# Second expert layer with one 32x32 array tile per expert, interleaved PSUM writes and paired-word transposes

### What does this kernel compute?

```python
def _L0_ffn_ref(x, Wc, bc, W1, b1, W2, b2):
    b, s, d = x.shape
    g = Wc.shape[1]
    grouped = x.reshape(b, s // g, g, d)
    logits = jnp.einsum('bntd,des->bntes', grouped, Wc) + bc
    tie = jnp.linspace(0.0, 1e-06, g, dtype=x.dtype).reshape(-1, 1, 1)
    logits = logits + tie
    perm = (logits == jnp.max(logits, axis=-3, keepdims=True)).astype(x.dtype)
    permuted = jnp.einsum('bntd,bntes->bnesd', grouped, perm)
    inner = jax.nn.relu(jnp.einsum('bnesd,esdf->bnesf', permuted, W1) + b1)
    result_permuted = jnp.einsum('bnesf,esdf->bnesd', inner, W2) + b2
    result = jnp.einsum('bnesd,bntes->bntd', result_permuted, perm)
    return result.reshape(b, s, d)
x = x + jnp.tanh(g_xattn[0]) * _L0_xattn_ref(_layernorm(x, axis=-1), ctx_1024, ...)
x = x + jnp.tanh(g_ffn[0]) * _L0_ffn_ref(_layernorm(x, axis=-1), L0_ffn_Wc, ...)
```

### What does the change do?

The second expert layer runs in 14 windows (7 blocks of groups, two column halves), one after the other without a loop. Each expert is a matmul of its own with 32 rows and 32 output partitions and 256 columns; 16 of them are a set, over two PSUM banks, with two experts in alternating words. GpSimd's widening is gone. ScalarE copies two banks at a time; VectorE's transposes take and write pairs of words. The sums of a quarter's 128 columns stand apart from the biases, and come up to two windows later. The four PSUM banks of the products hold two sets at a time, and three buffers hold transposed answers. W2 is loaded in 128 transfers, where 32 stood. In the first layer the order of the experts is another, and b1 is loaded in 16 parts.

```diff
-    w1_v = a["L0_ffn_W1"].rearrange("(r g) s (p t) f -> p r (g s) (t f)", r=4, t=DT)
+    w1_v = a["L0_ffn_W1"].rearrange("(k r) s (p t) f -> p r k s (t f)", r=4, t=DT)
...
-                                     w1_v[:, r, bass.ds(k * JB, JB), :]).then_inc(w1_in[par], 16)
+                                     w1_v[:, r, bass.ds(k, 1), :, :].rearrange("p k s x -> p (k s) x")).then_inc(w1_in[par], 16)
...
-                    b1_v = a["L0_ffn_b1"].rearrange("(r g) s f -> r f (g s)", r=4)
+                    b1_v = a["L0_ffn_b1"].rearrange("(k r) s f -> r s f k", r=4)
                     for r in range(4):
-                        sp.dma_start(b1[r * F:(r + 1) * F, :], b1_v[r]).then_inc(b1_in, 16)
+                        for s in range(JB):
+                            sp.dma_start(b1[r * F:(r + 1) * F, s::JB], b1_v[r, s]).then_inc(b1_in, 16)
...
-                    src = ps[:, 4 + t % 4, 0:P // 2].bitcast(F16).rearrange("p (r k j) -> p r k j", r=4, j=JB)
-                    dst = perm[:, t, :].rearrange("p (k r j) -> p r k j", r=4, j=JB)
-                    dve.tensor_copy(dst, src).then_inc(perm_copied, 1)
+                    src = ps[:, 4 + t % 4, 0:P // 2].bitcast(F16)
+                    dve.tensor_copy(perm[:, t, :], src).then_inc(perm_copied, 1)
...
-    JG = 4
     QW = C // 4
     HW = C // 2
     YT = QW // 32
-    FQ = NJ // JG
-    RING = 4
-    TILES = TB // P
-    PAIRS = TILES // 2
-    w2_v = a["L0_ffn_W2"].rearrange("(r g) s (q y t) f -> r q y (g s) (t f)", r=4, q=4, t=YT)
+    WINS = 2 * NBLK
+    SETS = 8
+    UNITS = 3
+    PAIRS = TB // P // 2
+    w2_v = a["L0_ffn_W2"].rearrange("(k r) s (q y t) f -> r q y k s (t f)", r=4, q=4, t=YT)
     x2_v = scratch["x2"].rearrange("b q d -> (b q) d")
     out_v = out.rearrange("b q d -> (b q) d")
     hid_v = scratch["hidden"].rearrange("j p n -> p j n")
             return es.enter_context(nc.semaphore(name))
 
         w2T = sb("w2T", [P, NJ, C])
-        answers = sb("answers", [P, 2, GB, HW])
-
-        w2_raw = answers[:, :, :, :].rearrange("p h n d -> p (h n d)").rearrange("p (q j t f) -> p q j t f", q=4, j=NJ, t=YT)
-        stage = sb("stage", [P, 2, NJ, QW])
-        hid = sb("hid", [P, NJ, GB])
-        wide = sb("hidden_wide", [P, NJ, 4, GB])
+        stage = sb("stage", [P, 2, HW, 32])
+        answers = sb("answers", [P, UNITS, GB // 2, QW, 2])
+
+        w2_raw = [answers[:, u, :, :, :].rearrange("p a d b -> p (a d b)") for u in range(UNITS)]
+        w2_raw.append(stage[:, 1, 0:QW, :].rearrange("p d j -> p (d j)"))
+        w2_raw = [v.rearrange("p (k s t f) -> p k s t f", s=4, t=YT, f=F) for v in w2_raw]
+        w2T_v = w2T[:, :, :].rearrange("p (k s) d -> p k s d", s=4)
+        hid = sb("hid", [P, 2, NJ, GB])
         choices = sb("choices", [P, TB], F16)
-        permR = sb("permR", [P, TB], F32R)
+        permR = sb("permR", [P, 2, TB], F32R)
...
+        W2_ORDER = [(0, 0), (1, 0), (0, 1), (1, 1), (2, 0), (3, 0), (2, 1), (3, 1)]
...
-                def load_w2(q, half):
+                def load_w2(n):
+                    q, e = W2_ORDER[n]
                     for r in range(4):
-                        js = slice(half * NJ // 2, (half + 1) * NJ // 2)
-                        sp.dma_start(w2_raw[r * 32:(r + 1) * 32, q, js, :, :].rearrange("y j t f -> y j (t f)"),
-                                     w2_v[r, q, :, js, :]).then_inc(w2_in[2 * q + half], 16)
+                        for k in range(e, NJ // 4, 2):
+                            sp.dma_start(w2_raw[q][r * 32:(r + 1) * 32, k, :, :, :].rearrange("y s t f -> y s (t f)"),
+                                         w2_v[r, q, :, k, :, :]).then_inc(w2_in[n], 16)
 
...
+                for w in range(WINS):
+                    k = w // 2
+                    if w % 2 == 0 and k + 1 < NBLK:
+                        if k >= 1:
+                            sp.wait_ge(down, SETS * w)
+                        load_hidden(k + 1)
+                        sp.wait_ge(perm_cast, k + 1)
+                        load_choices(k + 1)
                     for i in range(PAIRS):
-                        sp.wait_ge(added, ev(pair(k, h, i), 1))
-                        sp.dma_start(rows(out_v, k, h, i), x2[:, i, :, :]).then_inc(x2_out[i], 16)
-                        i2, h2, k2 = (i + 2, h, k) if i + 2 < PAIRS else (i + 2 - PAIRS, 1 - h, k + h)
-                        if known(k2) and k2 >= NBLK:
-                            continue
-                        if not (known(k) and k2 == 0 and h2 == 0):
-
-                            sp.wait_ge(x2_out[i2], 16 * (2 * k2 + h2))
-                        elif i2 == PAIRS - 1:
-                            sp.wait_ge(b2_low, 1)
-                        load_x2(k2, h2, i2)
...
-            @block.gpsimd
-            def _(pool):
-                make_masks(nc, pool, pieces, masks)
-                pool.wait_ge(masks, 3)
-
-                def one(k):
-                    if not parts(k)[0]:
-                        return
-                    pool.wait_ge(hid_in, 16 * ev(k, 1))
-                    for g in range(FQ):
-                        if not (known(k) and k == 0):
-
-                            pool.wait_ge(down, ev(k - 1, 4 * FQ, 3 * FQ + g))
-                        at = slice(g * JG, (g + 1) * JG)
-                        pool.tensor_tensor(wide[:, at, :, :], hid[:, at, :].unsqueeze(2).broadcast_to([P, JG, 4, GB]),
-                                           pieces[:, :].unsqueeze(1).unsqueeze(3).broadcast_to([P, JG, 4, GB]), ALU.mult).then_inc(wide_made, 1)
-
-                blocks(pool, one)
+                        sp.wait_ge(added, PAIRS * w + i + 1)
+                        sp.dma_start(rows(out_v, w, i), x2[:, i, :, :]).then_inc(x2_out[i], 16)
+                    if w + 1 < WINS:
+                        for i in range(PAIRS):
+                            sp.wait_ge(x2_out[i], 16 * (w + 1))
+                            load_x2(w + 1, i)
+                for i in range(PAIRS):
+                    sp.wait_ge(x2_out[i], 16 * WINS)
 
...
-                def one(k):
-                    here, _ = parts(k)
-                    if not here:
-                        return
-                    for q in range(4):
-                        for g in range(FQ):
-                            act.wait_ge(down, ev(k, 4 * FQ, q * FQ + g))
-                            if g == 0 and not (known(k) and k == 0 and q < 2):
-
-                                act.wait_ge(turned, ev(k, 4, q - 2) if q >= 2 else ev(k - 1, 4, q + 2))
-                            act.activation(stage[:, q % 2, g * JG:(g + 1) * JG, :], ps[:, g % RING, :].rearrange("p (j d) -> p j d", j=JG),
-                                           ACT.Copy).then_inc(staged, 1)
-                        if q == 1:
-
-                            act.wait_ge(choices_in, 16 * ev(k, 1))
-                            if not (known(k) and k == 0):
-                                act.wait_ge(summed, ev(pair(k - 1, 1, PAIRS - 1), 1))
-                            act.activation(permR[:, :], choices[:, :], ACT.Copy).then_inc(perm_cast, 1)
-
-                blocks(act, one)
+                def cast(k):
+                    act.wait_ge(choices_in, 16 * (k + 1))
+                    if k >= 2:
+                        act.wait_ge(summed, PAIRS * 2 * (k - 1))
+                    act.activation(permR[:, k % 2, :], choices[:, :], ACT.Copy).then_inc(perm_cast, 1)
+
+                cast(0)
+                for w in range(WINS):
+                    for n in range(SETS):
+                        e, sp2, rp = n // 4, n // 2 % 2, n % 2
+                        act.wait_ge(down, SETS * w + n + 1)
+                        if n == 0 and w == 1:
+                            act.wait_ge(w2_turned, 8)
+                        if n == 0 and w >= 2:
+                            act.wait_ge(turned, 2 * (w - 1))
+                        dst = stage[:, w % 2, :, :].rearrange("p d (e r c s) -> p e c r d s", e=2, r=4, c=2)
+                        act.activation(dst[:, e, sp2, 2 * rp:2 * rp + 2, :, :],
+                                       ps[:, 2 * rp:2 * rp + 2, :].rearrange("p b (d s) -> p b d s", s=2),
+                                       ACT.Copy).then_inc(staged, 1)
+                    if w % 2 == 1 and w // 2 + 1 < NBLK:
+                        cast(w // 2 + 1)
 
             @block.vector
             def _(dve):
-                def turn_w2(q):
-                    for half in range(2):
-                        js = slice(half * NJ // 2, (half + 1) * NJ // 2)
-                        dve.wait_ge(w2_in[2 * q + half], 64)
-                        dve.transpose(w2T[:, js, q * QW:(q + 1) * QW].rearrange("p j (y t) -> p j t y", t=YT),
-                                      w2_raw[:, q, js, :, :]).then_inc(w2_turned, 1)
-
-                turn_w2(0)
+                def turn_w2(n):
+                    q, e = W2_ORDER[n]
+                    dve.wait_ge(w2_in[n], 16 * 16)
+                    for k in range(e, NJ // 4, 2):
```

(251 more changed lines are left out.)

12 lines of the change are left out of this document (1 added, 11 removed).

### What did one profiled run look like?

One profiled execution on the slowest core, in us unless ns is written; L12 is line 12 of the kernel. 1 busy time (PEld: TensorE's weight loads), 2 busy tenths in 40 slices (PEclk: granted clock), 3 DMA queues, 4 the chain that ended last, 5 costly groups with the idle time before them and its releaser, 6 DMA issues. The chain is left out here.

```text
span 1970.2 us, 42752 instructions
## 1 busy us (share of the span) xinstructions
PE 1836.2 (93%) x16576; PEld 1625.4 (82%) x16576; DVE 1271.6 (65%) x2088; ACT 736.1 (37%) x1459; POOL 507.3 (26%) x545
## 2 busy tenths in 40 slices
PE   8999999999999999999999999994798858999997
PEld 6889999999999999999999989983677656777775
DVE  4666666666766666676666666743243378777776
ACT  2333433343434343443344333421243422343342
POOL 0242223322332233222422242313143011111110
PEclk9999999999999999999999999996899979999998
DMA  5122322232123222322222122107822292333333
GB/s 187 51 75 94 107 70 68 89 106 79 68 85 105 84 68 81 104 89 68 78 101 96 68 74 96 64 19 205 225 65 65 63 208 68 89 105 94 103 95 116
DMA packets 173460, 185.98 MB, mean 94 GB/s; under 512 B 42656, under 2 KB 137376, under 8 KB 169248
## 3 DMA queue, kind: packets, MB, share of 16 engines
q1 hardware_dynamic: 173376, 184.74, 31.2%
HBM read 135.16 MB, written 49.55 MB: 94 GB/s over the span
## 5 line engine op out<-in xcount | busy, mean ns | idle before, releaser
L479 POOL TENSOR_TENSOR ctxL<-ctx_raw,ctxH 125x512 fp32r<-125x512 f32 x192 | 253.5, 1355 | 36.6 <-ACT ctxH L567 36.6
L1340 DVE STREAM_TRANSPOSE answers<-stage 128x4096 f32<-128x4096 f32 x28 | 230.1, 8329 | 17.7 <-ACT stage L1304 17.6
L1385 PE MATMUL ps_down<-w2T,hidden_wide 128*128 128x128 f32 x1792 | 211.8, 282 | 30.7 <-DVE w2T L1321 21.3
L1385 PEld LDWEIGHTS ps_down<-w2T,hidden_wide 128*128 128x128 f32 x1792 | 208.6, 197 | 36.8 <-DVE w2T L1321 23.9
L727 PE MATMUL ps<-probsTL,ctxH 125*128 125x224 f32 x768 | 216.4, 282 | 0.0
L1304 ACT ACTIVATE stage<-ps_down 128x512 f32<-128x512 f32 x224 | 132.2, 597 | 213.6 <-PE ps_down L1385 199.1
L729 PE MATMUL ps<-probsTH,ctxH 125*128 125x224 f32 x768 | 210.8, 274 | 0.0
L728 PE MATMUL ps<-probsTH,ctxL 125*128 125x224 f32 x768 | 210.1, 274 | 0.0
L495 ACT ACTIVATE probs<-ps,exp_shift 128x750 f32<-128x750 f32 x64 | 56.7, 886 | 403.8 <-DVE exp_shift L600 403.8
L472 POOL TENSOR_TENSOR x<-x,out_bias_row 128x512 f32<-128x512 f32 x64 | 81.2, 1290 | 452.1 <-DMA x<-in_x 444.0
L727 PE MATMUL ps<-ctxTL,atH 128*96 128x376 f32 (+1 forms) x512 | 172.6, 337 | 0.9 <-DVE x L637 0.9
(11 more groups left out here) (140 smaller groups left out, 4150.2 us busy)
## 6 DMA issues: line engine op xcount, KB each, us to landing
ctx_raw<-in_ctx SPq DMA_DIRECT2D x32, 1500.0 KB
x_pairs<-x_scratch SPq DMA_DIRECT2D x56, 256.0 KB, 3.4
out<-x_pairs SPq DMA_DIRECT2D x56, 256.0 KB, 2.5
tok<-halves_scratch SPq DMA_DIRECT2D x3, 3584.0 KB, 28.8
xn<-in_x SPq DMA_DIRECT2D x32, 256.0 KB, 3.2
x<-in_x SPq DMA_DIRECT2D x32, 256.0 KB, 4.3
x_scratch<-x SPq DMA_DIRECT2D x32, 256.0 KB, 2.0
halves_scratch<-token_halves SPq DMA_DIRECT2D x32, 256.0 KB, 2.9
```

Of the source, the lines that this page charges most:

```text
L479: pool.tensor_tensor(ctxL[:, c, :], ctx_raw[1 - par][:, c, :], ctxH[:, c, :].bitcast(F32), ALU.subtract).then_inc(ctx_low, 1)
L1340: dve.transpose(answers[:, q // 2, :, at].rearrange("p n d -> p d n"), stage[:, q % 2, :, :].rearrange("p j d -> p d j")).then_inc(turned, 1)
L1385: mm = pe.matmul(ps[:, g % RING, i * QW:(i + 1) * QW], wide[:, j, :, :].rearrange("p r n -> p (r n)"), w2T[:, j, q * QW:(q + 1) * QW], sta ...
```

### What were the times without the change?

| what | value |
|---|---|
| time, median of 3 (lowest to highest) | 1969.33 us (1968.81 to 1974.33) |
| span of the profiled execution | 1970.2 us |
| PE busy in the span | 1836.2 us (93%) |
| DVE busy in the span | 1271.6 us (65%) |
| ACT busy in the span | 736.1 us (37%) |
| POOL busy in the span | 507.3 us (26%) |
| PE busy from 1700 to 1750 us (in the second expert layer) | 46.19 of 50 us |
| DVE busy from 1700 to 1750 us | 38.77 of 50 us |
| ACT busy from 1700 to 1750 us | 20.51 of 50 us |

### Did it help?

Change in run time: -4.7%.

| | median us (lowest to highest) | ratio, 95% interval |
|---|---|---|
| before | 1969.62 (1968.81 to 1974.33) | |
| after | 1877.05 (1875.09 to 1878.56) | 0.9526 (0.9513 to 0.9540) |

The account below looks back on a forecast made before the run. TensorE was taken to set the second expert layer's pace: 9.6 us of products paced by ScalarE's copies plus 8.0 of sums make 17.6 us a window instead of 24.4. Fourteen gains of 6.8 us give 95 us: 1874 us, range 1840 to 1932.

Parts of the forecast that it names:

- Products halved by the row groups, ScalarE's copies then the pace: 9.6 us a window: Second expert layer: two overlapping row groups cut products to 7.9 us; eight 1024-element ScalarE copies, at most 9.6 us, pace them.
- four column groups alone bring no gain: Second expert layer's products: column tile overlap alone gives 123 ns per 256 columns, 15.7 us a window, against 14.6 before.
- Sums stay near 8.0 us: TensorE's sums in the second expert layer: still near 8.0 us a window, in more, smaller matmuls.
- Nothing else holds a window: Second expert layer: each of fourteen windows takes 17.6 us, a gain of 6.8; no wait for loads was counted.
- Faster transposes: 5.5 us: VectorE, second expert layer: a 4096-element transpose takes 5.5 us instead of 8.33, so VectorE needs 14.6 us a window.
- The start of the stage is left as it was: Head of the second expert layer: W2 moves the same bytes in more transfers, with no change in time.
- The rival without row-group overlap: about 1960 us: Second expert layer: if row groups don't overlap, TensorE needs 23.7 us a window; no separate chance given.

### Why was the prediction right?

**The main cause.** The second expert layer's window, half of a block of 32 groups, took 24.4 us and takes 13.8 where it waits for no load. Of these 10.6 us, 6.8 are the products (14.6 to 7.8 us), 2.0 the biases and sums (8.0 to 6.0), and 1.8 a wait for a transpose that is gone, since the sums now come a window or two later; no run put that wait back. The products are shorter because each is one expert's 32 rows, and a set of 16 runs over four column groups and two row groups of the array. With each set put in one row group and all else kept, two sets took 2.84 instead of 1.79 us at the same full clock, so eight would take 11.4: about half of the 6.8 us is the overlap of the row groups, and the other half is there without it. That kernel took 1957.58 us instead of 1877.05, so 80.5 of the 92.6 us were gone; but its window took 23.8 us, 3.3 of them over 13.8 by the products at full clock and 6.7 by a lower granted clock (0.72 in that window), while the wait for the hidden values, told of below, was gone. What lowered the clock was not separated: a kernel that kept both row groups was granted 0.58 in a window of 24.3 us. Three parts of the change were needed beside the row groups: with single words in the transposed answers the kernel took 1903.75 us, with PSUM not interleaved 1910.40, with the biases back beside their sums 1901.36. These losses overlap, hold some of the lower clock too, and do not add up.

**Where the prediction stood.** It said 1874 us, with 1840 to 1932 as the range; the time is 1877.05. The total came out in part by luck. It was fourteen windows at a gain of 6.8 us each, 24.4 to 17.6. Half blocks took 25.0 us on average before and windows 16.5 after, a gain of 8.5, so the rest of the stage behind the first block's products became 107.2 us shorter; a start of the stage that was 14.2 us longer, and that the sum had put at nothing, took the surplus back. Within the 17.6 us two more errors met a third of the other sign.

- *Products halved by the row groups, ScalarE's copies then the pace: 9.6 us a window.* The products came down as said, 7.9 us forecast and 7.8 measured (13.84 - 2.1 - 3.9 beside biases and sums), but the pace is not ScalarE's, and that step was 1.8 us too long. Two sets took about 2.05 us where the next banks were still being copied and 1.79 where not. A copy took 1.12 us, not 1.2, and it ran under the sums and biases as well: ScalarE was busy for 8.66 of a window's 13.84 us and TensorE for 13.55. The claim that four column groups alone bring no gain, 15.7 us a window, missed too: with one row group eight sets take 11.4 us, less than the 14.6 before.
- *Sums stay near 8.0 us.* Missed by 2.0 us. Biases took 2.1 us and the two rounds of sums 3.9 us together. Before, every tile of 128 tokens changed between 128-row, 128-column biases and 32-column sums and showed a gap of 0.41 us; after, sixteen biases stand in a row. Putting them back beside the sums brought a gap of 0.21 us back between the tiles, and biases and sums took 8.3 us. That made a full-clock window 16.8 us instead of 13.8, 0.7 of it because six sets then stand in a row and wait for ScalarE. With the step above, the sum was 3.8 us too long for a window without a wait, 17.6 for 13.8.
- *Nothing else holds a window.* Missed, and it hid most of the two steps above. In five of the fourteen windows TensorE waited for the hidden values, whose load stands behind the stores and loads of x2 in SyncE's order: a window of 20.7 us instead of 13.8, with the clock at 1.2 GHz for the first 4.7 us behind the wait. That is why the mean is 16.5 us and not 13.8. With this one load issued a window earlier the kernel took 1850.69 us.
- *Faster transposes: 5.5 us.* Right in kind, and 4.44 us measured, 1.1 less than forecast. VectorE needs 11.8 us a window with 2.9 us of adds and is no bound. That the pairs of words do most of it was shown: without them one took 7.39 us, where the kernel before took 8.33.
- *The start of the stage is left as it was.* Missed by 14.2 us. W2 comes in 128 transfers of about 0.5 us of issue each where 32 stood, and the first block's products ended 86.7 us after the first load instead of 72.4. With half of the transfers issued by GpSimd the last of W2 came 7.3 us sooner from the first load on, and the kernel took 1867.06 us; what makes up the other half of the 14.2 us was not tried.
- *The rival without row-group overlap: about 1960 us.* The run with one row group gave 1957.58, again by errors that cancelled: a set took 1.42 us, not 1.97, biases and sums at full clock 6.0, not 8.0, and the clock granted in its windows was 0.74 on average where the sum had taken full clock.

The sum that the traces give is 2.4 us less ahead of the stage, 14.2 more at its start and 107.2 less behind the first block's products: 95.4 us less.

### What carries over to other kernels?

Small matmuls are worth placing in different row groups as well as column groups (here 1.79 instead of 2.84 us for 32 of them), and the layout that feeds the copy and the transpose behind them decides whether the gain arrives: here two neighbouring words in each write brought the copy from 2.06 to 1.12 us and the transpose from 7.39 to 4.44. Group the matmuls of one tile shape: here each change from 32-column sums back to 128-column biases was a gap of 0.2 to 0.4 us. Check a total that comes out against its terms, since here a longer start and shorter windows cancelled. When a step shrinks from 24 to 14 us, look again at every load that is issued behind stores in one queue, and at the number of transfers that one engine issues.

### What did the runs show of the hardware?

- One transpose of 128 x 4096 fp32 words: 8.33 us with strided read and single words written 1024 bytes apart, 7.39 with contiguous read and single words 512 bytes apart, 4.44 with contiguous read and pairs written.
- A copy of 128 x 1024 words from PSUM to SBUF: 1.12 us with pairs written 128 bytes apart, 2.06 with single words.
- Thirty-two fp32 products of 32 rows, 32 output partitions and 256 columns, over four column groups at full clock: 1.79 us over two row groups, 2.84 with one row group a set. Writing every second word of PSUM or neighbouring words made no difference, 1.79 us.
- A busy TensorE was not granted the full clock in every kernel: 0.74 at 98.7% busy with one row group a set (1660 to 1900 us), 0.58 at 96% busy in one window with two row groups and the biases beside the sums, 0.98 at 95% busy (161.41 of 170 us) with two row groups and no wait for the hidden values. Which property of the work lowers it was not settled.
- After 4.7 us of idle time TensorE ran at half clock for the next 4.7 us (1725.35 to 1730.0 us).
